# Stage B in steps of one row tile, and the shared expert's square and products moved within the last expert pass

**Profile.** One profiled execution on the slowest core, in us unless ns is written; L12 is line 12 of the kernel. 1 busy time (PEld: TensorE's weight loads), 2 busy tenths in 40 slices (PEclk: granted clock), 3 DMA queues, 4 the chain that ended last, 5 costly groups with the idle time before them and its releaser, 6 DMA issues.

```text
span 68.9 us, 1685 instructions; the slowest of 8 cores (67.9 to 68.9 us)
## 1 busy us (share of the span) xinstructions
PE 62.0 (90%) x636; PEld 48.7 (71%) x636; DVE 38.4 (56%) x140; ACT 32.7 (47%) x72; POOL 26.1 (38%) x59
## 2 busy tenths in 40 slices
PE   3985999999997989999999989999958999999950
PEld 2743769568776968988799767689926877777830
DVE  0057656248085129065462886998653529799820
ACT  2602464478239294970002324485212445699720
POOL 5604097945937965439400087100030001460000
PEclk9999999999999999999999999999999999999999
DMA  0641798000005994011011111000000000000002
GB/s 0 149 120 37 170 278 336 22 0 10 0 0 66 166 190 87 10 29 37 11 28 22 26 29 37 20 10 0 0 0 0 0 0 0 0 10 0 0 0 76
DMA packets 3944, 3.40 MB, mean 49 GB/s; under 512 B 2272, under 2 KB 3424, under 8 KB 3936
## 3 DMA queue, kind: packets, MB, share of 16 engines
q1 hardware_dynamic: 3504, 2.37, 12.5%
q0 software_dynamic: 144, 0.85, 7.3%
q10 hardware_dynamic: 288, 0.07, 0.4%
HBM read 3.62 MB, written 0.13 MB: 54 GB/s over the span
## 4 chain that ended last, share of the span: by engine, by line
PE 73%; DVE 6%; POOL 5%; DMA 5%; ACT 4%; issue 2%; DVEq 0%; POOLq 0%
PE banks L915 60%; DMA x_sb<-in_x 5%; PE banks L1078 3%; PE banks L1211 3%; POOL rn L320 2%; ACT p L792 2%; PE banks L986 2%; POOL rstd L312 1%; POOL rstd L308 1%; DVE qn L500 1%; PE banks L1346 1%; PE banks L1117 1%; PE banks L974 1%; PE banks L1310 1%; PE banks L1272 1%
## 5 line engine op out<-in xcount | busy, mean ns | idle before, releaser
L915 PE MATMUL banks<-idle 128*128 128x256 bf16 x65 | 11.0, 311 | 1.1 <-DVE idle L431 1.1
L308 POOL TENSOR_TENSOR rstd<-ve,neghalf 128x2 f32<-128x2 f32 x3 | 2.1, 699 | 20.1 <-DVE ve L416 20.1
L915 PEld LDWEIGHTS banks<-idle 128*128 128x128 bf16 x65 | 7.2, 114 | 2.5 <-DVE idle L431 1.1
L915 PE MATMUL banks<-qT,kT 64*128 64x254 f32 (+3 forms) x76 | 7.6, 325 | 0.0
L915 PE MATMUL banks<-vals,p 128*64 128x65 f32 x192 | 7.2, 226 | 0.3 <-POOL p L337 0.3
L915 PEld LDWEIGHTS banks<-vals,p 128*64 128x64 f32 x192 | 6.3, 137 | 1.5 <-issue 1.3
L915 PEld LDWEIGHTS banks<-qT,kT 64*128 64x128 f32 (+1 forms) x76 | 5.6, 181 | 1.5 <-issue 1.0
L337 POOL TENSOR_SCALAR_AFFINE_SELECT p<-p 128x128 f32<-128x128 f32 (+1 forms) x16 | 4.3, 293 | 4.3 <-ACT p L792 3.0
L792 ACT ACTIVATE p<-banks,shift,krn 128x508 f32<-128x508 f32 x6 | 4.3, 772 | 3.3 <-PE banks L915 3.3
L320 POOL TENSOR_TENSOR rn<-ss,neghalf 128x8 f32<-128x8 f32 x3 | 4.9, 1647 | 0.1
L915 PE MATMUL banks<-wq,xgT 128*128 128x256 f32 (+1 forms) x20 | 4.7, 357 | 0.0
(11 more groups left out here) (202 smaller groups left out, 131.1 us busy)
## 6 DMA issues: line engine op xcount, KB each, us to landing
half<-in_half POOLq DMA_DIRECT2D x1, 832.0 KB, 8.5
wout<-in_wout SPq DMA_DIRECT2D x1, 512.0 KB, 6.4
late<-in_late SPq DMA_DIRECT2D x1, 396.0 KB, 7.0
wdn<-half SPq DMA_DIRECT2D x24, 16.0 KB, 1.8
wq<-in_wq SPq DMA_DIRECT2D x2, 128.0 KB, 3.8
wq<-in_wq SPq DMA_DIRECT2D x1, 256.0 KB, 4.5
x_sb<-in_x SPq DMA_DIRECT2D x1, 128.0 KB, 3.3
kvw<-in_kvw SPq DMA_DIRECT2D x1, 128.0 KB, 4.1
```

The lines of the kernel that those rows point to most:

```text
L308: nc.gpsimd.tensor_tensor(rstd[:], ve[:], neghalf[:, 0:TILES], ALU.pow).then_inc(s_rstd, 1)
L915: return nc.tensor.matmul(out_, lhsT, rhs, start=start, stop=stop, skip_group_check=True)
```

**Old kernel.**

| | us |
|---|---|
| time before, median of 3 runs (70.32 to 70.64) | 70.48 |
| the profiled execution's own time | 70.59 |
| its span on the slowest core (core 1; all cores 67.9 to 68.9) | 68.9 |
| TensorE matmul busy | 62.0 (90%) |
| VectorE busy | 38.4 (56%) |
| ScalarE busy | 32.7 (47%) |
| GpSimd busy | 26.1 (38%) |
| TensorE's share of the chain that ended last | 73% |

**Reference program.**

```python
# stage B: one head, causal; S = 256, D = 128
Q = t @ Wq.T + bq;  K = t @ Wk.T + bk;  V = t @ Wv.T + bv        # t = layernorm(x)
attn = where(causal, (Q @ K.T) / sqrt(128), -inf)
x = x + softmax(attn) @ V

# expert pass: 8 experts, the best 2 for a row, 176 hidden, and a shared expert
scores = sigmoid(t @ gate_w.T)                                    # t = layernorm(x)
routed_in = t[token] * score[token, expert]
routed = square(relu(bf16(routed_in) @ w_up[e].T)) @ w_down[e].T  # summed over the chosen experts
shared = square(relu(t @ shared_w_up.T)) @ shared_w_down.T
x = x + routed + shared
```

**Change tried.** Stage B: each tile has its own statistics, power and normalization (one VectorE instruction that subtracts and multiplies, in place of two), and its own turn, key and query products. The order on TensorE is: turn of tile 0, the mask products, two spins, turn of tile 1, key and query of tile 0, query of tile 1, key of tile 1. The results of turns, keys and queries lie in other PSUM banks. In the last expert pass, ScalarE squares the shared expert's hidden values directly after their relu, ahead of the relus of groups 4 and 5, and TensorE's shared products stand ahead of group 3 in place of behind it. The rest of the diff renames `LONG_FIRST` to `LAST_ORDER`.

```diff
@@ -66,12 +66,12 @@
         ("even", 3), ("odd", 3), ("ends", 0), ("late", 3)]
 JOB_SIMS = [1, 2, 3, 4, 4, 5, 6, 6, 7, 8, 8, 9, 10]
 RING = 4
-LONG_FIRST = (1, 0)
-
-
-
-SPINS_START, SPINS_ROWS, SPINS_COPY, SPINS_PAIR, SPINS_X, SPINS_HOP, SPINS_NORM, SPINS_EXP = 17, 1, 0, 2, 3, 3, 3, 5
-SPINS_LATE, SPINS_MEANS, SPINS_GATES, SPINS_DOWN = 14, 4, 3, 4
+LAST_ORDER = (1, 0)
+
+
+
+SPINS_START, SPINS_ROWS, SPINS_COPY, SPINS_PAIR, SPINS_X, SPINS_HOP, SPINS_NORM = 17, 1, 0, 2, 3, 3, 3
+SPINS_LATE, SPINS_TILE, SPINS_SIM, SPINS_MEANS, SPINS_GATES, SPINS_DOWN = 14, 2, 5, 4, 3, 4
 
 UNITS = [1, 2, 5, 3, 4, 6]
 SHARED_AT, ADD_X_AT = 3, 3
...
@@ -250,8 +251,10 @@
         heads_out = two[:, :, 0:4 * VW].rearrange("p t (h v) -> p t h v", h=4)
         ends_out = ring[1][0:HEADS * ENDS, 0:VW]
 
+        b_rows = [ring[0][:, 0:P], two[:, 0, 0:P]]
+        b_queries = [tr[:, 0:P], ring[0][:, 0:P]]
+        b_keys = [ring[1][:, 0:P], two[:, 1, 0:P]]
         b_sims = [ring[3][:, 0:P], yb[:, 0:SEQ]]
-        b_queries = [tr[:, 0:P], ring[0][:, 0:P]]
         y_banks = [(ring[0][:, 0:P], ring[3][:, 0:P])] + [(tr[:, 0:P], yb[:, 0:P])] * 3
         up_banks = [two[:, 0], two[:, 1], ring[2], ring[3], two[:, 0], two[:, 1]]
         row_banks = [ring[0], ring[3]]
...
@@ -391,9 +395,12 @@
                     nc.gpsimd.tensor_copy(wup4[:, r0:r0 + n, q].rearrange("p r (a i) -> p r a i", i=ROWS), for_four).then_inc(s_l_up_weights, 1)
             norm_rstd(1)
             experts(0)
-            norm_rstd(2)
+            pool.wait_ge(s_b_ve0, 1)
+            nc.gpsimd.tensor_tensor(rstd[:, 0:1], ve[:, 0:1], neghalf[:, 0:1], ALU.pow).then_inc(s_b_rstd0, 1)
+            pool.wait_ge(s_ve, 2)
+            nc.gpsimd.tensor_tensor(rstd[:, 1:2], ve[:, 1:2], neghalf[:, 0:1], ALU.pow).then_inc(s_rstd, 1)
             norm_rstd(3)
-            last_experts(LONG_FIRST)
+            last_experts(LAST_ORDER)
 
         @block.vector
         def _(dve):
...
@@ -632,18 +639,33 @@
 
             dve.wait_ge(s_y_psum[0], 2)
             nc.vector.bn_stats(stats[:, 0, :], y_banks[1][0]).then_inc(s_bn, 1)
+            dve.wait_ge(s_bn, 2 * TILES + 1)
+            nc.vector.bn_aggr(mv[:, 0, :], stats[:, 0, :]).then_inc(s_b_mv, 1)
+            dve.wait_ge(s_b_mv, 1)
+            ts(ve[:, 0:1], mv[:, 0, 1:2], LN_EPS, None, ALU.add).then_inc(s_b_ve0, 1)
             dve.wait_ge(s_y_psum[1], 2)
-            dve.wait_ge(s_x[1], 2)
             nc.vector.bn_stats(stats[:, 1, :], y_banks[1][1]).then_inc(s_bn, 1)
-            norm_moments(2)
-            norm_centre(2)
-            norm_apply(2)
+            dve.wait_ge(s_bn, 2 * TILES + 2)
+            nc.vector.bn_aggr(mv[:, 1, :], stats[:, 1, :]).then_inc(s_mv, 1)
+            dve.wait_ge(s_mv, 3)
+            ts(ve[:, 1:2], mv[:, 1, 1:2], LN_EPS, None, ALU.add).then_inc(s_ve, 1)
+
+            def b_normed(t):
+                dve.wait_ge(s_b_rstd0, 1) if t == 0 else dve.wait_ge(s_rstd, 2)
+                dve.wait_ge(s_x[t], 2)
+                ts(normed[:, t], x[:, t], mv[:, t, 0:1], rstd[:, t:t + 1], ALU.subtract, ALU.mult).then_inc(s_normed[t], 1)
+
+            def b_key(t):
+                dve.wait_ge(s_b_k_psum, t + 1)
+                ts(kTb[:, t * P:(t + 1) * P], b_keys[t], hd("bk"), -CAUSAL_SCALE, ALU.add, ALU.mult).then_inc(s_b_kT, 1)
+
+            b_normed(0)
+            b_normed(1)
             dve.wait_ge(s_b_tT_psum, 2)
-            nc.vector.tensor_copy(tT[:, P:], ring[3][:, 0:P]).then_inc(s_b_tT_dve, 1)
-            dve.wait_ge(s_b_k_psum, 1)
-
-            ts(kTb[:], ring[1][:, 0:SEQ], hd("bk"), -CAUSAL_SCALE, ALU.add, ALU.mult).then_inc(s_b_kT, 1)
-            for i, t in enumerate(LONG_FIRST):
+            nc.vector.tensor_copy(tT[:, P:], b_rows[1]).then_inc(s_b_tT_dve, 1)
+            b_key(0)
+            b_key(1)
+            for i, t in enumerate(LAST_ORDER):
                 dve.wait_ge(s_b_sim, i + 1)
                 nc.vector.tensor_reduce(smin[:, t:t + 1], b_sims[t], AX.X, ALU.min).then_inc(s_b_min, 1)
             dve.wait_ge(s_b_v_psum, 1)
...
@@ -846,15 +868,20 @@
             experts(0)
 
 
-            take_second(1)
-            act.wait_ge(s_bn, 2 * TILES + 1)
-            nc.scalar.copy(x[:, 0], y_banks[1][0]).then_inc(s_x[0], 1)
+            for t in range(TILES):
+                act.wait_ge(s_y_psum[t], 2)
+                act.wait_ge(s_bn, 2 * TILES + t + 1)
+                nc.scalar.copy(x[:, t], y_banks[1][t]).then_inc(s_x[t], 1)
+
+            def b_query(t):
+                act.wait_ge(s_b_q_psum, t + 1)
+                activate(qTb[:, t * P:(t + 1) * P], b_queries[t], ACT.Identity, bias=hd("bq")).then_inc(s_b_qT, 1)
+
             act.wait_ge(s_b_tT_psum, 1)
-            nc.scalar.copy(tT[:, 0:P], yb[:, 0:P]).then_inc(s_b_tT_act, 1)
-            for i, t in enumerate(LONG_FIRST):
-                act.wait_ge(s_b_q_psum, i + 1)
-                activate(qTb[:, t * P:(t + 1) * P], b_queries[t], ACT.Identity, bias=hd("bq")).then_inc(s_b_qT, 1)
-            for i, t in enumerate(LONG_FIRST):
+            nc.scalar.copy(tT[:, 0:P], b_rows[0]).then_inc(s_b_tT_act, 1)
+            b_query(0)
+            b_query(1)
+            for i, t in enumerate(LAST_ORDER):
                 act.wait_ge(s_b_min, i + 1)
                 activate(prob[:, t * P:(2 * t + 1) * P], b_sims[t], ACT.Exp, bias=smin[:, t:t + 1], scale=-1.0,
                          accum_out=psums[:, t:t + 1]).then_inc(s_b_exp, 1)
...
@@ -895,19 +922,20 @@
                 activate(hl[:, 3], up_banks[3][:], ACT.Relu).then_inc(s_l_relu, 1)
                 act.wait_ge(s_l_up_shared, 1)
                 activate(sr4[:], ring[1][:, 0:SEQ + P], ACT.Relu).then_inc(s_l_relu_shared, 1)
+                act.wait_ge(s_l_relu_shared, 1)
+                activate(sq4[:], sr4[:], ACT.Square).then_inc(s_l_sq_shared, 1)
                 act.wait_ge(s_l_up, 5)
                 activate(hl[:, 4], up_banks[4][:], ACT.Relu).then_inc(s_l_relu, 1)
                 act.wait_ge(s_l_up, GROUPS)
                 activate(hl[:, 5], up_banks[5][:], ACT.Relu).then_inc(s_l_relu, 1)
-                act.wait_ge(s_l_relu_shared, 1)
-                activate(sq4[:], sr4[:], ACT.Square).then_inc(s_l_sq_shared, 1)
                 act.wait_ge(s_l_relu, 5)
                 activate(hs[:, 5], hl[:, 5], ACT.Square).then_inc(s_l_sq_act, 1)
-                close(LONG_FIRST[1])
-
-            last_experts(LONG_FIRST)
-            act.wait_ge(s_x[LONG_FIRST[1]], 4)
-            act.dma_start(out[0:P, :], x[:, LONG_FIRST[1]]).then_inc(s_stored, 16)
+                close(order[1])
+
+            last_experts(LAST_ORDER)
+            second = LAST_ORDER[1]
+            act.wait_ge(s_x[second], 4)
+            act.dma_start(out[second * P:(second + 1) * P, :], x[:, second]).then_inc(s_stored, 16)
 
         @block.tensor
         def _(pe):
...
@@ -1266,29 +1294,40 @@
             experts(0)
 
 
+            def b_turn(t):
+                pe.wait_ge(s_normed[t], 2)
+                nc.tensor.transpose(b_rows[t], normed[:, t], ident).then_inc(s_b_tT_psum, 1)
+
+            def b_project_key(t):
+                mm(b_keys[t], lt("wkb"), tT[:, t * P:(t + 1) * P]).then_inc(s_b_k_psum, 1)
+
+            def b_project_query(t):
+                mm(b_queries[t], lt("wqb"), tT[:, t * P:(t + 1) * P]).then_inc(s_b_q_psum, 1)
+
             spin(SPINS_LATE)
-            for t in range(TILES):
-                pe.wait_ge(s_normed[t], 2)
-                nc.tensor.transpose((yb, ring[3])[t][:, 0:P], normed[:, t], ident).then_inc(s_b_tT_psum, 1)
-            spin(SPINS_HOP)
-            pe.wait_ge(s_b_tT_act, 1)
-            pe.wait_ge(s_b_tT_dve, 1)
-            mm(ring[1][:, 0:SEQ], lt("wkb"), tT[:]).then_inc(s_b_k_psum, 1)
-            for t in LONG_FIRST:
-                mm(b_queries[t], lt("wqb"), tT[:, t * P:(t + 1) * P]).then_inc(s_b_q_psum, 1)
+            b_turn(0)
+            pe.wait_ge(s_x[1], 2)
             mm(yb[:, P:SEQ], hf("identb"), hf("maskb"), True, False)
             mm(ring[3][:, 0:P], hf("identb"), hf("maskb"), True, False)
-            pe.wait_ge(s_b_qT, 1)
+            spin(SPINS_TILE)
+            b_turn(1)
+            pe.wait_ge(s_b_tT_act, 1)
+            b_project_key(0)
+            b_project_query(0)
+            pe.wait_ge(s_b_tT_dve, 1)
+            b_project_query(1)
+            b_project_key(1)
+            pe.wait_ge(s_b_qT, 2)
             pe.wait_ge(s_b_kT, 1)
             mm(yb[:, 0:P], qTb[:, P:], kTb[:, 0:P], False, False)
+            pe.wait_ge(s_b_kT, 2)
             mm(yb[:, P:SEQ], qTb[:, P:], kTb[:, P:], False, True).then_inc(s_b_sim, 1)
-            pe.wait_ge(s_b_qT, TILES)
             mm(ring[3][:, 0:P], qTb[:, 0:P], kTb[:, 0:P], False, True).then_inc(s_b_sim, 1)
             for t in range(TILES):
                 cols = slice(t * P, (t + 1) * P)
                 last = mm(ring[2][:, cols], tT[:, cols], lt("wvb"))
             last.then_inc(s_b_v_psum, 1)
-            spin(SPINS_EXP)
```

(35 more changed lines are left out.)

**Estimate beforehand.** Stage B was taken as a relay of short dependent steps whose latency counts in full. Its 0.7 us (0.2 copy, 0.5 products) plus 0.1 us in the last pass take 0.8 off 70.48: 69.7 us, range 69.35 to 70.15.

**Outcome.** Run time went down by 1.0%.

The changed kernel took 69.74 us (median of 5 runs, from 69.39) beside 70.64 us (median of 5) of the kernel before on the same chip. One run of the changed kernel (70.98) and two of the kernel before (71.97 and 71.98) fell in a slower state that this chip shows now and then whatever the kernel, and the ratio of the two kernels, 0.9895 with a 95% interval of 0.987 to 0.9921, leaves these three out. On the 70.48 us of before this ratio makes 69.74 us, a gain of 0.74 us (0.56 to 0.92).

The account below looks back on a forecast made before the run.

Parts of the forecast that it names:

- Products: Stage B, TensorE: tile 1's query alone first, tile 0's products in the copy's shadow, under half of 0.90 us; gains 0.5 us.
- The narrow powers bring nothing by themselves: Stage B powers: one column takes about 0.57 us, but the second starts 0.15 us later, ending as the joint one did.
- Tile 1's copy 0.2 us earlier: Stage B: tile 1 alone through one normalization, turn and copy; copy starts at about 51.3 instead of 51.52, gaining 0.2 us.
- Last pass: Last expert pass: shared products fill TensorE's 0.17 us wait for group 3, ScalarE's later relus just fit; gains 0.1 us.
- The way to end slower: Relu delay stalls VectorE's groups 3 to 5 by 0.5 us each, second power 0.4 us late: 70.9 us; chance of slower 0.04.

**Why the prediction came out right, and where one step did not.**

The forecast was 69.7 us in a range of 69.35 to 70.15, and 0.8 us of gain. The measured ratio was 0.9895, which on the 70.48 us of before makes 69.74 us. The main cause of the gain: in stage B, TensorE projects tile 0 while tile 1 is still on its way and then does the query of tile 1 first, instead of waiting for both tiles and doing all the keys first. With the old products put back alone, the first minimum of the softmax came 0.49 us later, and the ratio to before rose from 0.9895 to 0.9962.

Point by point:

- **Products, forecast 0.5 us: right.** The reasoning was that 0.90 us of TensorE's products behind the copy of tile 1 would fall to less than half. From the start of that copy to the first minimum it was 2.54 us before and 2.04 us after.
- **"The narrow powers bring nothing by themselves": this is the step that missed.** For tile 1 it held. One column took 0.57 us, as forecast (a straight line through 0.73 us for two columns and 1.01 for four gives 0.59). Tile 1's statistics started 0.14 us later than before (0.62 us behind the first statistics instead of 0.48; forecast 0.15), and its power ended at 1.96 us, beside 2.01 for the joint power before (all from the first statistics). But with joint statistics and one joint power in the changed kernel, the first minimum came 0.21 us later, because tile 0 then has no head start and its products stand in front of those of tile 1. The forecast 0.5 us of the products needs this split: the sum held it, but the split was priced at nothing.
- **Tile 1's copy 0.2 us earlier, because tile 1 goes first and alone through one normalization and one turn: right in size, and in cause but for one word.** The copy came 0.17 us earlier. From the start of the normalization behind the last power to that copy it was 0.90 us before, with tile 1 behind tile 0, and 0.77 us after, with tile 1 alone; the start itself came 0.04 us earlier. Tile 1 does not go first: tile 0 is normalized while tile 1's power runs.
- **The order of copy and statistics was not in the prediction.** The kernel before with nothing changed but this, that ScalarE's copy of tile 1 comes behind VectorE's statistics of it instead of ahead, had the copy of the turned tile 1 start 0.28 us earlier. In the changed kernel this is no gain on top, by its rows: tile 0's small steps fill the time in which the statistics of tile 1 waited before. With one joint power and the new order the normalizations start 1.75 us behind the first statistics instead of the changed kernel's 1.99, so the split costs tile 1 0.24 us there, and gives back about as much by letting it go alone.
- **The one-instruction normalization, which the prediction gave no price, is a small loss.** With one joint power and the new order of copy and statistics, the copy of the turned tile 1 starts at 2.78 us with one instruction for each tile and at 2.65 with two, beside 2.76 in the changed kernel. The subtraction in its own instruction ran while GpSimd raised the power, so joining it to the multiplication took nothing off the chain, and the joint instruction is the longer one, 0.35 us beside 0.30.
- **Last pass, forecast 0.1 us: right.** The shared products took away TensorE's wait of 0.17 us. ScalarE's square of group 5 came 0.29 us later, as estimated (forecast 64.7 for 64.41), and TensorE was still busy with earlier groups. With the last pass put back as it was, the stretch from the first minimum to the closing copy went from 12.23 to 12.34 us.
- **The way to end slower** was a stall of the gate products by ScalarE's later relus, and a late second power. The gate products of groups 3 to 5 did move back, the last by 0.27 us, but TensorE ran through its last 12 products without a wait.

The parts add up: 0.17 us in front of tile 1's copy and 0.50 us behind it make the 0.67 us of stage B. With 0.11 us of the last pass it is 0.78 us, inside the 0.56 to 0.92 us of the timed ratio. Three things remain open. No run separates, within the 0.49 us of the products, tile 0's early products from the query of tile 1 going first. The changed kernel was not run with the old wait of the statistics for the copy; that this wait would hold nothing up there is read from rows. And the changed kernel with the old normalization in two instructions was not tried.

**What to carry to other kernels.**

In a relay between engines, look for the product that the next engine really waits for, put it first, and do the other tile's share in the time that the last tile spends in transit; this was worth 0.49 us of 70 here with no work removed. Read a diff for waits that change sides, not only for instructions: letting the statistics go ahead of a copy gave the kernel before 0.28 us by itself. But what such a change gives alone is not its share in a larger change, where something else can fill the same time. Before fusing two instructions, see whether the first of them runs in the shadow of another engine; if it does, the fusion shortens nothing.

**What the runs showed of the hardware.**

- **A wait cost more than its idle time.** In the kernel before, VectorE's second statistics had 0.18 us of idle time in front of them, but removing their wait for ScalarE's copy brought them 0.27 us forward (0.48 to 0.21 us behind the first) and the first minimum 0.29 us. Without a wait the second instruction starts 0.09 us before the first has ended: 0.21 us after a start, with 0.30 us of duration. One that waits for its own engine's last result starts 0.02 us behind the end of that (48.79 to 48.81 in the chain of the changed kernel). The page "VectorE: DVE Perf Modes" of the Trainium skill, section "The DRAIN you can't avoid", says that the next instruction doesn't start until the pipe is empty, and also that a next one that is not held starts earlier; the 0.09 us of overlap agree with the second. For eight copies it found that a semaphore behind each costs nothing extra. Here a step that waits for the one in front of it starts 0.02 us behind its end, and one that doesn't 0.09 us ahead of it; for these short steps the measurement decides.
- **ScalarE's bias has a price.** Its copy of 128 x 128 from PSUM took 0.27 us, an activation of the same size with a bias read from each partition 0.38 us (the query copy in the chain). The page "ScalarE: Activation LUTs" of the Trainium skill, section "What ACT_TABLE_LOAD costs", puts about 0.09 us on each such operand. The trace agrees roughly, with 0.11, though these are two different instructions.
- **A stretch repeats far better than a time.** Counted from an instruction of the stage, the same stretch agreed within 0.02 us of its median on all 8 cores, while the starts of that instruction lay up to 0.98 us apart (47.60 to 48.58 before). That let one profile show the 0.11 us of the last pass, which a ratio with an interval of 0.982 to 0.995 could not.
